# Second graph layer: the diagonal score block joins the mirrored blocks

**Profile.** The page is one execution under the profiler, slowest core; times in us unless marked ns, Lnnn a source line. Parts: engine busy times, 40 slices in busy tenths (PEclk is TensorE's granted clock), DMA queues, the critical chain, the costliest instruction groups (busy, mean ns, idle before and its releaser), DMA issues.

```text
span 398.6 us, 7474 instructions
## 1 busy us (share of the span) xinstructions
PE 374.6 (94%) x2880; PEld 360.1 (90%) x2880; DVE 316.1 (79%) x635; ACT 256.7 (64%) x388; POOL 79.2 (20%) x83
## 2 busy tenths in 40 slices
PE   0699999999999999999999969999999989999996
PEld 0599999999999999999988957999999979989996
DVE  3686479998999799969789757879899976776672
ACT  0445488887887687968265567556766746486771
POOL 3231001011000003100101900111012222234754
DMA  7873005535244505000005217534435531322101
GB/s 222 252 213 105 2 2 142 175 107 137 73 119 140 162 12 175 24 1 2 2 0 171 82 53 219 147 125 147 125 106 162 164 94 34 73 60 53 49 15 42
DMA packets 22686, 39.73 MB, mean 100 GB/s; under 512 B 3072, under 2 KB 9984, under 8 KB 22656
## 3 DMA queue, kind: packets, MB, share of 16 engines
q1 hardware_dynamic: 13120, 22.55, 19.2%
q0 software_dynamic: 8448, 16.78, 14.4%
q10 hardware_dynamic: 1088, 0.00, 0.1%
HBM read 37.23 MB, written 2.10 MB: 99 GB/s over the span
## 4 chain that ended last, share of the span: by engine, by line
PE 80%; DVE 7%; issue 4%; DMA 4%; ACT 3%; SPq 1%; POOL 0%; DVEq 0%; ACTq 0%
PE ps L270 18%; PE ps L1049 8%; PE ps L1050 8%; PE ps L1064 7%; PE ps L1066 7%; PE ps L1065 7%; PE ps L1175 6%; PE ps L1177 6%; PE ps L1176 6%; PE ps L1159 3%; DMA mask_t<-in_adj_t_dram 3%; DMA w_raw<-in_L_gnn_W_gcnb_dram 1%; PE ps L1007 1%; DVE stage_lo L636 1%; DVE kept L867 1%
## 5 line engine op out<-in xcount | busy, mean ns | idle before, releaser
L1175 PE MATMUL ps<-s_hi,pt_hi 128*128 128x258 f32 x256 | 75.1, 293 | 0.8 <-POOL pt_lo L393 0.8
L1064 PE MATMUL ps<-ab_hi,e_hi 128*128 128x258 f32 x256 | 72.4, 283 | 0.0
L1177 PE MATMUL ps<-s_hi,pt_lo 128*128 128x258 f32 x256 | 72.1, 282 | 0.0
L1065 PE MATMUL ps<-ab_lo,e_hi 128*128 128x256 f32 x256 | 72.1, 282 | 0.0
L1066 PE MATMUL ps<-ab_hi,e_lo 128*128 128x258 f32 x256 | 72.0, 281 | 0.0
L1176 PE MATMUL ps<-s_lo,pt_hi 128*128 128x256 f32 x256 | 71.9, 281 | 0.0
L393 POOL TENSOR_TENSOR pt_lo<-kept,pt_hi 128x512 fp32r<-128x512 f32 (+3 forms) x36 | 43.8, 1238 | 120.2 <-ACT pt_hi L565 120.2
L1049 PE MATMUL ps<-ab_hi,adj_ring 128*128 128x258 f32 x256 | 61.8, 282 | 0.0
L1050 PE MATMUL ps<-ab_lo,adj_ring 128*128 128x258 f32 x256 | 61.8, 282 | 0.0
L1175 PEld LDWEIGHTS ps<-s_hi,pt_hi 128*128 128x128 f32 x256 | 48.3, 189 | 1.0 <-issue 1.0
L1176 PEld LDWEIGHTS ps<-s_lo,pt_hi 128*128 128x128 f32 x256 | 48.6, 190 | 0.0
(11 more groups left out here) (133 smaller groups left out, 811.5 us busy)
## 6 DMA issues: line engine op xcount, KB each, us to landing
adj_ring<-in_adj_t_dram POOLq DMA_DIRECT2D x16, 1024.0 KB, 5.5
mask<-in_adj_dram SPq DMA_DIRECT2D x10, 512.0 KB, 4.0
mask_t<-in_adj_t_dram SPq DMA_DIRECT2D x8, 512.0 KB, 3.8
x_sb<-in_x_dram SPq DMA_DIRECT2D x4, 512.0 KB, 7.4
out_dram<-o_sb SPq DMA_DIRECT2D x16, 128.0 KB, 1.7
mask_t<-in_adj_t_dram SPq DMA_DIRECT2D x2, 448.0 KB, 6.6
mask<-in_adj_dram SPq DMA_DIRECT2D x2, 448.0 KB, 6.4
mask_t<-in_adj_t_dram SPq DMA_DIRECT2D x2, 384.0 KB, 3.9
```

Source lines behind the costliest of these rows:

```text
L1064: nc.tensor.matmul(ps[:, t, 0:DX], hi, ab_hi[:, j, 0, 0:DX], start=(j == 0), stop=False)
L1065: nc.tensor.matmul(ps[:, t, 0:D], hi, ab_lo[:, j, 0, 0:D], start=False, stop=False)
L1175: nc.tensor.matmul(o[:, 0:DX], pt_hi[:, j, :], s_hi[:, j, :], start=(j == 0), stop=False)
L1177: last = nc.tensor.matmul(o[:, 0:DX], pt_lo[:, j, :], s_hi[:, j, :], start=False, stop=(j == NT - 1))
```

**Old kernel.**

| what | value |
| --- | --- |
| time, median of 3 runs | 399.66 us (398.59 to 400.98) |
| the profiled execution | 400.28 us, span 398.6 us |
| granted TensorE clock | 1.0 of full speed |
| PE busy | 374.6 us, 94% of the span |
| DVE, ACT, POOL busy | 316.1, 256.7, 79.2 us |
| chain that ended last | PE 80%, DVE 7%, issue 4%, DMA 4%, ACT 3% |
| transposes of `em` on PE (L1159) | 136 |
| POOL's low part of a chunk (L393) | 36, mean 1.24 us |
| PE waits ahead of the products (L1175) | 0.8 us in all, for POOL's low part |
| DVE's first idle time after 306 us, by the timeline | 0.48 us, at 321.23 us |

**Task.**

```python
node_att = softmax(x @ node_w, axis=0)
h = x @ edge_w
e = h @ h.T                               # symmetric
e = where(adj > 0, e, -9e15)              # adj is not symmetric
edge_att = softmax(e, axis=1)
output = adj * (node_att * edge_att) @ (x @ weight) + bias
```

**Modification.** The strip that row i keeps starts with block i itself (from row 1 on), so the diagonal block is masked with the transposed adj as well and goes the way of the kept blocks; row i transposes blocks i+1 to 15 only, and row 15 has none. `em` still holds the diagonal block for the row maximum. `kept` grows by two blocks in each of eight slots. Strip (8, second half) now has eight blocks and therefore moves to `mask_t1`: from row 8 on the buffers alternate the other way round. The bias buffer becomes the second output buffer, so rows from 1 on are written out only after all four additions of the bias to x. The first layer's large buffers are declared in another order.

```diff
-        bias_bc = sb("bias_bc", [P, D])
+        o_sb = sb("o_sb", [P, 2, D])
+        bias_bc = o_sb[:, 1, :]
...
-        kept = sb("kept", [P, NT - HALF, NT - 1, P])
+        kept = sb("kept", [P, NT - HALF, NT + 1, P])
...
+        def kept_blocks(i):
+            return i + 1 if i > 0 else 0
+
+        def own_from(i):
+            return kept_blocks(i)
+
         def kept_span(i, h):
-            return max(i + 1, h * HALF), (h + 1) * HALF
+            return max(i, 1, h * HALF), (h + 1) * HALF
...
         def strip_slot(i, h):
-            return h if i < HALF else i % 2
+            return h if i < HALF else (i + 1) % 2
...
         def kept_chunk(i, q):
-            return 4 * q, min(4 * q + 4, i)
+            return 4 * q, min(4 * q + 4, kept_blocks(i))
+
+        def chunks_of(i):
+            return (kept_blocks(i) + 3) // 4 if i < NT else 0
...
         def own_quarters(i):
-            return range(i // 4, 4)
+            return range(own_from(i) // 4, 4)
...
             def exp_own(i):
-                w = em[:, i % 2, i * P:N]
-                act.wait_ge(nmax_ready, i + 1)
-                nc.scalar.activation(w, w, ACT.Exp, bias=neg_max[:, i % 2:i % 2 + 1]).then_inc(p_ready, 1)
+                if own_from(i) < NT:
+                    w = em[:, i % 2, own_from(i) * P:N]
+                    act.wait_ge(nmax_ready, i + 1)
+                    nc.scalar.activation(w, w, ACT.Exp, bias=neg_max[:, i % 2:i % 2 + 1]).then_inc(p_ready, 1)
...
             def kept_minus_max(i, q):
                 dve.wait_ge(mbc_done, i)
+                dve.wait_ge(kept_ready, kept_count(i, 1))
...
             def finish_row(i):
-                dve.wait_ge(xbias_ready, 2 + i // GT)
+                dve.wait_ge(xbias_ready, 2 if i == 0 else 1 + NG)
...
             def transpose_quarter(i, q):
-                for j in range(max(4 * q, i), 4 * q + 4):
+                for j in range(max(4 * q, own_from(i)), 4 * q + 4):
```

More of the change, by code:

```diff
@@ L72, in build_two_graph_blocks @@
             gate_bias = sb("gate_bias", [P, 2], f32, l0)
[L73 to L78, removed]
             s_right = sb("s_right", [P, NT], f32, l0)
@@ L87, in build_two_graph_blocks @@
             coef_a = sb("coef_a", [P, GT], f32, l0)
+            ab_hi = sb("ab_hi", [P, NT, 2, DE], f32r, l0)
+            ab_lo = sb("ab_lo", [P, NT, 2, DE], f32r, l0)
+            adj_ring = sb("adj_ring", [P, NT, GN], f32r, l0)
+            e_hi = sb("e_hi", [P, ER, 2, GN], f32r, l0)
+            e_lo = sb("e_lo", [P, ER, 2, GN], f32r, l0)
+            sl_bc = sb("sl_bc", [P, N], f32, l0)
             yb, ya = z_sb[:, 0, :, :], z_sb[:, 2, :, :]
@@ L128, in build_two_graph_blocks @@
         row_coef = sb("row_coef", [P, 2])
-        o_sb = sb("o_sb", [P, 2, D])
         v_sb = sb("v_sb", [P, NT])
@@ L230, in kept_column @@
                 return kept[:, i - HALF, j0:j1, :]
-            at = NT - 1 - i
+            at = NT - i
             return kept[:, HALF - 1 - i, at + j0:at + j1, :]
         def strip_slot(i, h):
-            return h if i < HALF else i % 2
+            return h if i < HALF else (i + 1) % 2
         def strip_turn(i, h):
-            strips = [(n, g) for n in range(NT - 1) for g in range(2) if kept_span(n, g)[0] < kept_span(n, g)[1]]
+            strips = [(n, g) for n in range(NT) for g in range(2) if kept_span(n, g)[0] < kept_span(n, g)[1]]
             return [u for u in strips if strip_slot(*u) == strip_slot(i, h)].index((i, h))
         def strip_before(i, h):
-            strips = [(n, g) for n in range(NT - 1) for g in range(2) if kept_span(n, g)[0] < kept_span(n, g)[1]]
+            strips = [(n, g) for n in range(NT) for g in range(2) if kept_span(n, g)[0] < kept_span(n, g)[1]]
             return [u for u in strips if strip_slot(*u) == strip_slot(i, h)][strip_turn(i, h) - 1]
         def kept_chunk(i, q):
-            return 4 * q, min(4 * q + 4, i)
+            return 4 * q, min(4 * q + 4, kept_blocks(i))
+        def chunks_of(i):
+            return (kept_blocks(i) + 3) // 4 if i < NT else 0
         def chunk_count(i, q):
-            return sum((n + 3) // 4 for n in range(i)) + q + 1
+            return sum(chunks_of(n) for n in range(i)) + q + 1
         def own_quarters(i):
-            return range(i // 4, 4)
+            return range(own_from(i) // 4, 4)
         def own_quarter_count(i, q):
-            return sum(len(own_quarters(n)) for n in range(i)) + q - i // 4 + 1
+            return sum(len(own_quarters(n)) for n in range(i)) + q - own_from(i) // 4 + 1
         def row_bank(i):
@@ L285, in _ @@
             sp.dma_start(bgc_bc[:, :], b_gcnb.partition_broadcast(P)).then_inc(vec_loaded, 16)
-            sp.dma_start(bias_bc[:, :], bias.partition_broadcast(P)).then_inc(vec_loaded, 16)
+            sp.dma_start(bias_bc, bias.partition_broadcast(P)).then_inc(vec_loaded, 16)
             sp.dma_start(gate_bias[:, 0:1], ba.partition_broadcast(P)).then_inc(vec_loaded, 16)
@@ L371, in _ @@
             pool.wait_ge(vec_loaded, 64)
-            nc.gpsimd.tensor_scalar(bias_bc[:, :], bias_bc[:, :], 0.5, None, ALU.add).then_inc(xbias_ready, 1)
+            nc.gpsimd.tensor_scalar(bias_bc, bias_bc, 0.5, None, ALU.add).then_inc(xbias_ready, 1)
             pool.wait_ge(xbias_ready, 1)
@@ L386, in _ @@
                 xs = x_sb[:, g * GT:(g + 1) * GT, :]
-                nc.gpsimd.tensor_tensor(xs, xs, bias_bc[:, :].unsqueeze(1).broadcast_to([P, GT, D]), ALU.add
+                nc.gpsimd.tensor_tensor(xs, xs, bias_bc.unsqueeze(1).broadcast_to([P, GT, D]), ALU.add
                                         ).then_inc(xbias_ready, 1)
             for i in range(1, NT):
-                for q in range((i + 3) // 4):
+                for q in range(chunks_of(i)):
                     j0, j1 = kept_chunk(i, q)
@@ L539, in exp_own @@
             def exp_own(i):
-                w = em[:, i % 2, i * P:N]
-                act.wait_ge(nmax_ready, i + 1)
-                nc.scalar.activation(w, w, ACT.Exp, bias=neg_max[:, i % 2:i % 2 + 1]).then_inc(p_ready, 1)
+                if own_from(i) < NT:
+                    w = em[:, i % 2, own_from(i) * P:N]
+                    act.wait_ge(nmax_ready, i + 1)
+                    nc.scalar.activation(w, w, ACT.Exp, bias=neg_max[:, i % 2:i % 2 + 1]).then_inc(p_ready, 1)
             def transposed_hi(i, q):
-                j0 = max(4 * q, i)
+                j0 = max(4 * q, own_from(i))
                 m = own_quarter_count(i, q) - 1
@@ L578, in _ @@
                 quarters = list(own_quarters(i))
-                chunks = (n + 3) // 4 if n < NT else 0
+                chunks = chunks_of(n)
                 if i > 0:
-                    kept_hi(i, (i + 3) // 4 - 1)
+                    kept_hi(i, chunks_of(i) - 1)
                 if n < HALF:
@@ L880, in column_maxima @@
                 if 1 <= j < NT - 1:
-                    k0, k1 = kept_span(j, 1)
-                    k0, k1 = k0 - HALF, k1 - HALF
+                    k0, k1 = max(j + 1 - HALF, 0), HALF
                     before = kept[:, k0:k1, 0, :] if j == 1 else col_max[:, k0:k1, :]
@@ L1142, in column_maximum @@
                 if before > 0:
-                    pe.wait_ge(sub_ready, chunk_count(before, (before + 3) // 4 - 1))
+                    pe.wait_ge(sub_ready, chunk_count(before, chunks_of(before) - 1))
                 nc.tensor.transpose(ps[:, row_bank(i), 0:P], found, ident[:, :]).then_inc(colt_done, 1)
@@ L1168, in quarter_products @@
                     pe.wait_ge(o_ready, i - 1)
-                if 4 * q < i:
+                if 4 * q < kept_blocks(i):
                     pe.wait_ge(klo_ready, chunk_count(i, q))
-                if 4 * q + 4 > i:
+                if 4 * q + 4 > own_from(i):
                     pe.wait_ge(ptlo_ready, own_quarter_count(i, q))
@@ L1209, in _ @@
                         score_half(n, 1)
-                    pe.wait_ge(p_ready, i + 1)
+                    if quarters:
+                        pe.wait_ge(p_ready, i + 1)
                     for q in quarters:
```

**Outcome.** The kernel now needs 0.64% more time.

The changed kernel takes 402.86 us (median of 13 runs, 400.87 to 404.93) against 400.74 us for the kernel before in the same job (13 runs, 398.46 to 401.17). The ratio is 1.0064, with a 95% interval of 1.0039 to 1.0088: it is slower, by some 2.1 to 2.6 us. The profiled execution took 402.94 us.

A forecast was written before the change was run, and what follows sets the result against it. PE was taken to set the pace in the second layer. Transposes saved (-1.4 us), row 7's later products (+1.3) and row 10 (+0.4) summed to +0.3 us: no change, 400.0 us, range 397.8 to 402.5.

The forecast's parts named there:

- +0.3 us: Whole kernel: -1.4 for transposes, +1.3 for row 7's later products, +0.4 around row 10; called no change, 400.0 us.
- Where the change would be paid back: Strip 8's mask load waits until strip 7 is kept at 318.55 us and lands at 322.4; ACT was ready at 316.82.
- 1.3 was forecast: Row 7's products, begun at 326.63 us before, start some 1.3 us later behind strip 8's late mask, despite quicker transposes.
- 327.9 - 318.55 = 9.35 us: From strip 7 kept to row 7's products: load 3.8 us, mask pass, exps, high part, POOL's low part, handoffs.
- The 1.4 us for all 15 transposes: Rows 1 to 15 on PE each lose one transpose of about 0.09 us, saving 1.4 us in all.
- the strongest way to slower: DVE gets some 0.35 us more per row, falls behind PE in the first seven rows, delays strip 8's load; near 403 us.
- PE's wait of 1.62 us for DVE's low part between row 7's transposes: Row 7 on PE has one quarter fewer transposes, which removes its wait of 1.62 us for the low part.
- 0.4 us more: Around row 10, where PE already waited 0.8 us for POOL behind a mask load, one more block adds perhaps 0.4 us.

The follow-up runs named there:

- three kernels built on the one before: The kernel before with one thing changed each: strip 8's mask loaded late, 402.41 us; shared bias buffer and buffer order, 400.75 us; extra VectorE work, 400.81 us.

**Why the prediction was wrong.**

The forecast was 400.0 us, no change, with a range of 397.8 to 402.5; the measured time is 402.86 us, 0.64% above the kernel before. Some of the distance in microseconds is not the change's: the forecast added +0.3 us to 399.66 us (3 runs of the kernel before), and the 13 runs beside the changed kernel have a median of 400.74. What has to be explained is +2.1 us instead of +0.3.

The main cause of the slower time is the late load of one mask. The eighth block of strip 8 (the blocks that row 8 keeps for later rows) pushes its transposed mask into the buffer that strip 7 uses, and the load cannot start before strip 7 has been kept. With that mask loaded early again and everything else of the change left in, the kernel took 400.60 us instead of 402.86, and its ratio to the kernel before was 0.9999.

- Where the change would be paid back was forecast rightly: strip 8's mask arrives late, ACT, which works in order, stands before it, and row 7's exps, high part and low part queue up behind. By the forecast's times ACT would wait about 5.6 us, and it waits 5.52. The Trainium skill, TensorE: Matmul & The Clock Gate, section "Architectural detail: the array is 16× 32×32, not 1× 128×128", says that ACT and DVE take their instructions strictly first in, first out; the trace agrees, as row 7's exp, which needs no transposed mask, starts at 325.07 us, only after the mask pass of 324.10.
- That row 7's products start 1.28 us later, counted from row 0's products, where 1.3 was forecast, is luck. The forecast let strip 7 be kept when it was before; it was kept 0.54 us later (72.46 us after row 0's products began instead of 71.92). And from there to the products it added up 327.9 - 318.55 = 9.35 us, where 8.82 were measured. The two misses cancel.
- The step that failed is the sum: it counted a gain twice. The 1.3 us compared the start of row 7's products in the changed kernel with their start before, so they already held whatever rows 1 to 7 save. The 1.4 us for all 15 transposes were then taken off once more. With the forecast's own numbers, only the eight transposes of rows 8 to 15 could still be taken off: 1.3 - 0.7 + 0.4 = +1.0 us and not +0.3. The rest of the miss are terms that stood at nothing: 0.70 us ahead of row 0's products, and losses in the last rows, so that rows 8 to 15 came to +0.11 us instead of -0.7 + 0.4 = -0.3.
- A transpose was taken for a little less than it is: from row 1 to row 4 the products come 0.43 us forward, 0.11 us each against 0.09 forecast. But it was not a gain in every row. In rows 5 and 6 the changed kernel loses 0.76 us, and PE stands there between transposes for DVE's low part:

```profile
305.36 0.66 PE L1169 MATMUL ps<-ident,em 128*128 128x128 f32 x4 [0.15 <-DVE pt_lo L922]
...
316.35 0.66 PE L1169 MATMUL ps<-ident,em 128*128 128x128 f32 x4 [0.40 <-DVE pt_lo L922]
```

  DVE had no idle time in these rows before. The forecast named this as the strongest way to slower, with 403 us (DVE falls behind PE and delays strip 8's load as well), but gave it nothing in the sum. It came about in part: DVE's delay costs PE these two waits, and it is the 0.54 us by which strip 7 is kept later, which the late load hands on to PE. That the loss in these rows is DVE's is read from the waits. By itself it does not explain the result: with the mask loaded early, rows 5 and 6 lose as much, and the time is that of the kernel before. One more masked block for DVE in rows 1 to 6 of the kernel before, without the rest of the change, left the time at 400.81 us, but put only 2.3 of the 7.1 us on DVE.
- PE's wait of 1.62 us for DVE's low part between row 7's transposes did go, as forecast, but the late load hid it. With the mask early, the step from row 6's to row 7's products is 9.96 us against 11.53 before; with it late it is 12.48. So the late load costs 2.5 us at that place: it takes back the gain of 1.6 us and adds 0.95 us. The forecast saw only its net effect and so valued it at half.
- In row 10, where PE already waited for POOL behind a mask load, 0.4 us more were forecast and 0.30 us appear: the wait grows from 0.76 to 1.17 us.
- Two losses were not forecast. Row 15's products start some 0.3 us later, because they wait for the output of row 13, and the multiply ahead of that output took 1.25 us on DVE instead of 0.16, held up by POOL (last section). And the stretch from row 0's scores to its products takes 17.74 us instead of 17.04, in a profile with a lowered clock there; three kernels built on the one before take 17.11 to 17.16 us with a lowered clock too, and the changed kernel with the mask loaded early takes 17.68, so some 0.6 us are the change's. Strip 1 has seven blocks in the first half instead of six: ACT's pass over its mask takes 0.95 us instead of 0.85, DVE's masking 1.48 instead of 1.28, and the mask's load, now larger, lets ACT begin 13.61 us after row 0's first scores instead of 13.21. Why the load landed later was not taken apart.

The steps add up: +0.70 (row 0), -0.43 (rows 1 to 4), +0.76 (5 and 6), +0.95 (7), -0.09 (8 and 9), +0.30 (10), -0.41 (11 to 14), +0.31 (15) = +2.09 us, against 2.12 us between the medians. Without the late load row 7 would be -1.57 instead of +0.95, and the sum -0.43 us; the profile with the mask loaded early has -0.36 us over the same stretch, and its time cannot be told from that of the kernel before. The transposes and the wait that the change saves pay for what it adds, and for little more.

**What to carry to other kernels.**

When an array grows by one block, look at which buffer its load lands in and who frees that buffer: here one block more moved a load behind the strip just before it, and a saving of 15 small instructions on the busiest engine was paid for with a stall of ACT of 5.52 us. If a late event fixes when a row can begin, compare that row's start before and after once; what the rows ahead of it save is already in that number. And an engine without slack beside the one that sets the pace can take back small savings within a few rows, as DVE did here in rows 5 and 6.

**What the runs showed of the hardware.**

- The same program ran with and without a fall of TensorE's clock: of 31 runs of the kernel before, three had a mean granted clock of 1.0 and the others 0.990 to 0.996. After a wait of 3.00 us on PE ahead of row 1's scores, the granted clock fell in five of the six profiles of this study, and not in that of the kernel before. Stretches of the changed kernel and then of the kernel before, with the busy time of PE, PEld, DVE, ACT and POOL, the granted clock, the DMA share and GB/s:

```profile
236.00:246.00 10.00, 7.03 (x31) 6.30 (x32) 6.27 (x21) 5.96 (x7) 0.00 (x0) 0.83 0.59 195
```

```profile
236.00:246.00 10.00, 6.87 (x38) 5.75 (x38) 6.79 (x22) 6.99 (x8) 0.00 (x0) 1.00 0.64 204
```

  In the changed kernel the pairs of 512 columns took 1.05 and then 0.76 us in this stretch and 0.62 us once the granted clock was back at 1.0, the level of 2.4 GHz. In the traces of the kernel before and of three kernels built on it, the fall hardly shows in the stretch from row 0's scores to its products (17.04 us without, 17.11 to 17.16 with it), since a wait for the mask and for DVE's low part follows and takes it up. Over whole runs the difference is larger: at 1.0 the kernel before takes 398.39 us in the mean, at 0.994 to 0.996 it takes 400.57. Its profiled execution took 400.28 us at 1.0, so no trace shows where these 2 us lie.
- A short instruction on DVE was held up by POOL. The multiply that makes a row's coefficient (`row_coef`, 128x1, once a row) takes 0.16 us when no low part is running on POOL as it starts. When one was running, the multiply ended 0.01 to 0.02 us after that low part and took up to 1.26 us; that was so in 7 of 16 rows of the kernel before and in 10 of 16 of the changed one. Ahead of row 5's output, first in the kernel before and then in the changed kernel:

```profile
312.74 0.50 DVE L933 TENSOR_TENSOR row_coef<-row_rsum,row_flag 128x1 f32<-128x1 f32 x1
310.26 2.96 POOL L393 TENSOR_TENSOR pt_lo<-kept,pt_hi 128x512 fp32r<-128x512 f32 x2 [8.05 <-ACT pt_hi L565]
...
314.37 0.78 DVE L943 TENSOR_TENSOR row_coef<-row_rsum,row_flag 128x1 f32<-128x1 f32 x1
311.89 3.24 POOL L402 TENSOR_TENSOR pt_lo<-kept,pt_hi 128x512 fp32r<-128x512 f32 x2 [8.20 <-ACT pt_hi L575]
```

  DVE's instruction ends at 313.24 us and POOL's at 313.22 before, 315.15 and 315.13 in the changed kernel. The 16 multiplies take 9.57 us in all instead of 5.83: 3.7 of the 7.1 us by which DVE is busy longer. POOL's chunks became longer by the diagonal block, and so DVE became later in rows 5 and 6 by more than its own new work. How much of the loss there goes back to this, no run shows.
- One load held back by its buffer also holds back what SyncE has to issue behind it. Row 5's output was ready at 315.19 + 0.48 = 315.67 us, and its store was issued 5 us later, after strip 8's load. SyncE's queue in the changed kernel (the first line is strip 7's load and strip 8's, merged):

```profile
309.46 11.31 SPq L323 DMA_DIRECT2D mask_t<-in_adj_t_dram  x2
320.81 0.43 SPq L344 DMA_DIRECT2D out_dram<-o_sb  x1
```

  The Trainium skill, DMA: Bandwidth & Descriptors, section "Anatomy of one DMA — SWDGE (gpsimd) path", says that DMA engines do not wait on semaphores and that the wait is taken on the issuing sequencer before dispatch. The trace agrees: the store went out 0.37 us after the load was issued at 320.44 us, and not when its output was ready; in the kernel before, where strip 8's load held nothing up, the store of row 5 went out at 313.79 us, right when the output was ready (313.28 + 0.48 = 313.76).
